# A layer norm's root taken with tokens on partitions, in a fused vision block with experts

## What was changed

The variance is now taken with tokens on partitions: for each of the 4 tiles of a chunk the squares are the stationary operand and one column of the constant is moved, which gives 98 partitions x 4 columns. ScalarE scales it and adds epsilon (98x4), GpSimd raises it to the power -0.5 (98x4), and PE spreads each column over 128 partitions and 98 tokens by a product of the broadcast column with the identity, into the bank that the variance had. ScalarE copies the centred values out of their bank, and VectorE multiplies them with the spread root, and by -1, in one operation. Ln, Exp and Square on ScalarE and the two correction operations on VectorE are gone for this norm.

```diff
@@ TAIL, PE and the orders of the turns
-                ("variance", 3), ("sum", 0), ("gates", 0), ("scale", 1), ("norm", 3), ("upper", 3), ...
+                ("variance", 3), ("sum", 0), ("gates", 0), ("spread", 3), ("scale", 1), ("norm", 3), ("upper", 3), ...
             def variance_out(c):
                 pe.wait_ge(sq_ready[2], c + 1)
-                pe.matmul(b_var[:, 0:CW], c_(C_MEAN, P), sq[:, 0, :], start=True, stop=True).then_inc(var_mm[2], 1)
+                for t in range(TILES):
+                    last = pe.matmul(b_var[0:PW, t:t + 1], sq[:, 0, t * PW:(t + 1) * PW], c_(C_MEAN, 1), start=True, stop=True)
+                last.then_inc(var_mm[2], 1)
+
+            def spread_out(c):
+                pe.wait_ge(rtok_ready, c + 1)
+                for t in range(TILES):
+                    last = pe.matmul(b_var[:, t * PW:(t + 1) * PW], rtok[:, t:t + 1].to_broadcast([PW, P]), c_(C_IDENT, PW, PW),
+                                     start=True, stop=True)
+                last.then_inc(spread_mm, 1)
...
                     if u == 2:
                         variance_out(r)
+                    if u == 3:
+                        spread_out(r)
...
-            between = {15: lambda: centre_out(2), 17: lambda: router_logits(1)}
+            between = {15: lambda: centre_out(2), 16: lambda: spread_out(2), 17: lambda: router_logits(1)}
@@ ScalarE
             def deviation_out(c):
                 act.wait_ge(var_mm[2], c + 1)
-                act.activation(logvar[:, 0, :], b_var[:, 0:CW], ACT.Ln, bias=c_(C_EPS, 1), scale=2.0).then_inc(logvar_ready[2], 1)
-                act.wait_ge(logvar_ready[2], c + 1)
-                act.activation(rstd[:, 0, :], logvar[:, 0, :], ACT.Exp, scale=-0.5).then_inc(rstd_ready[2], 1)
-                act.wait_ge(rstd_ready[2], c + 1)
-                act.activation(rstd2[:, 0, :], rstd[:, 0, :], ACT.Square).then_inc(rstd2_ready[2], 1)
+                act.activation(vareps[:, :], b_var[0:PW, 0:TILES], ACT.Identity, bias=c_(C_EPS, 1, PW), scale=2.0).then_inc(vareps_ready, 1)
+
+            def take_centred(c):
+                act.activation(x2flat[:, bass.ds(c * CW, CW)], b_cen[:, 0:CW], ACT.Copy).then_inc(centred_ready, 1)
...
                     if u == 2:
                         deviation_out(r)
+                        take_centred(r)
@@ VectorE
             def norm_out(c):
-                dve.wait_ge(rstd2_ready[2], c + 1)
-                dve.scalar_tensor_tensor(rstd2[:, 0, :], b_var[:, 0:CW], EPS / 2, rstd2[:, 0, :], ALU.add, ALU.mult).then_inc(refine_step[2], 1)
-                dve.wait_ge(refine_step[2], 2 * c + 1)
-                dve.scalar_tensor_tensor(rstd[:, 0, :], rstd2[:, 0, :], -1.5, rstd[:, 0, :], ALU.add, ALU.mult).then_inc(refine_step[2], 1)
-                dve.wait_ge(refine_step[2], 2 * c + 2)
-                dve.tensor_tensor(x2flat[:, bass.ds(c * CW, CW)], b_cen[:, 0:CW], rstd[:, 0, :], ALU.mult).then_inc(norm_ready[2], 1)
+                dve.wait_ge(spread_mm, c + 1)
+                dve.wait_ge(centred_ready, c + 1)
+                at = bass.ds(c * CW, CW)
+                dve.scalar_tensor_tensor(x2flat[:, at], x2flat[:, at], -1.0, b_var[:, 0:CW], ALU.mult, ALU.mult).then_inc(norm_ready[2], 1)
@@ GpSimd
+            pool.memset(mhalf[:, :], -0.5).then_inc(mhalf_ready, 1)
+
+            def root(c):
+                pool.wait_ge(mhalf_ready, 1)
+                pool.wait_ge(vareps_ready, c + 1)
+                pool.tensor_tensor(rtok[:, :], vareps[:, :], mhalf[:, :], ALU.pow).then_inc(rtok_ready, 1)
...
                     fetch(TILES * r + (TILES + 3 + u), TILES + 3 + u)
+                    if u == 2:
+                        root(r)
                     normalise(TILES * r + (TILES + 1 + u), (TILES + 1 + u) % 2)
...
-            tail({..., "upper": lower_x, ...})
+            tail({..., "variance": root, "upper": lower_x, ...})
```

More of the change, by code:

```diff
@@ L103, in build @@
         qbias = sb("qbias", [P, 1])
+        mhalf = sb("mhalf", [PW, TILES])
+        vareps = sb("vareps", [PW, TILES])
+        rtok = sb("rtok", [PW, TILES])
         qT = xenh
@@ L176, in build @@
         var_mm = [sem(f"var_mm{n}") for n in range(3)]
[L177 to L180, removed]
+        logvar_ready = [sem(f"logvar_ready{n}") for n in range(2)]
+        rstd2_ready = [sem(f"rstd2_ready{n}") for n in range(2)]
+        refine_step = [sem(f"refine_step{n}") for n in range(2)]
+        rstd_ready = [sem(f"rstd_ready{n}") for n in range(2)]
         norm_ready = [sem(f"norm_ready{n}") for n in range(3)]
+        mhalf_ready, centred_ready, vareps_ready, rtok_ready, spread_mm = (
+            sem("mhalf_ready"), sem("centred_ready"), sem("vareps_ready"), sem("rtok_ready"), sem("spread_mm"))
         qk_mm, q_ready, k_ready = sem("qk_mm"), sem("q_ready"), sem("k_ready")
@@ L252, in build @@
                 ("gate_up", 0), ("attend", 18), ("project", 3), ("centre", 3), ("choose", 1), ("scale", 0), ("logits", 2),
-                ("variance", 3), ("sum", 0), ("gates", 0), ("scale", 1), ("norm", 3), ("upper", 3), ("gates", 1), ("logits", 3),
+                ("variance", 3), ("sum", 0), ("gates", 0), ("spread", 3), ("scale", 1), ("norm", 3), ("upper", 3), ("gates", 1), ("logits", 3),
                 ("choose", 2), ("admit", 0), ("choose", 3), ("gate_up", 1), ("scale", 2), ("scale", 3), ("hidden", 0), ("gates", 2),
@@ L480, in _ @@
                 for u in range(TILES):
-                    attend(TILES * r + (FIRST + u), FIRST + u, (lambda: centre_out(r)) if u == 2 else None)
+                    attend(TILES * r + (FIRST + u), FIRST + u, {2: lambda: centre_out(r)}.get(u))
                     if u == 1:
@@ L557, in start_sum @@
                 pe.matmul(b_sum[c][:, 0:CW], zeros[:, :], bandk[0:1, :], start=True, stop=True).then_inc(down_mm, 1)
-            between = {15: lambda: centre_out(2), 17: lambda: router_logits(1)}
+            between = {15: lambda: centre_out(2), 16: lambda: spread_out(2), 17: lambda: router_logits(1)}
             tail({"logits": router_logits, "attend": lambda n: attend(n, n, between.get(n)),
-                  "project": project_out, "centre": centre_out, "variance": variance_out, "gates": gates_by_expert,
+                  "project": project_out, "centre": centre_out, "variance": variance_out, "spread": spread_out, "gates": gates_by_expert,
                   "gate_up": shared_gate_up, "sum": start_sum})
@@ L744, in _ @@
             tail({"logits": take_logits, "attend": last_turns, "centre": squares_out, "choose": exponentials_logits,
-                  "variance": deviation_out, "upper": upper_x, "gates": take_gT,
+                  "variance": lambda c: (deviation_out(c), take_centred(c)), "upper": upper_x, "gates": take_gT,
                   "hidden": shared_hidden})
@@ L1069, in last_turns @@
                     normalise(n - 1, (n - 1) % 2)
-            tail({"fetch": lambda n: fetch(n, n), "attend": last_turns, "upper": lower_x, "choose": chosen_exp, "scale": gates,
+            tail({"fetch": lambda n: fetch(n, n), "attend": last_turns, "variance": root, "upper": lower_x, "choose": chosen_exp, "scale": gates,
                   "hidden": lambda c: gated(c, c, half[:, :], c < 2)})
```

## What the kernel has to compute

```python
def _layernorm(x, axis=-1, eps=1e-05):
    m = jnp.mean(x, axis=axis, keepdims=True)
    v = jnp.var(x, axis=axis, keepdims=True)
    return (x - m) / jnp.sqrt(v + eps)

h = _L0_tok_ref(x, ...)                # patches @ W_patch, embeddings, a norm, @ W_out: [32, 49, 128]
h = h + _L0_attn_ref(_layernorm(h), ...)   # 8 heads, a banded bias, softmax, output projection
h = h + _L0_ffn_ref(_layernorm(h), ...)    # router, top 6 of 64 experts, 2 shared experts
# _L0_ffn_ref
router_logits = jnp.einsum('bsd,ed->bse', x, router_w) + bias
shared_out = silu(x @ shared_w_gate) * (x @ shared_w_up) @ shared_w_down / 2
topk_p, topk_i = jax.lax.top_k(jax.nn.softmax(router_logits), 6)
# each expert: silu(x @ w_gate) * (x @ w_up) @ w_down, weighted by its gate, up to its capacity
```

## The kernel as it stood

| what | value |
|---|---|
| median time | 359.16 us |
| the profiled execution | 358.9 us, its span 357.1 us |
| PE, PEld busy | 325.7 us (91%), 274.3 us (77%) |
| VectorE (DVE) busy | 236.8 us (66%) |
| ScalarE (ACT) busy | 207.7 us (58%) |
| GpSimd (POOL) busy | 265.3 us (74%) |
| 95 to 110 us: PE, DVE, ACT, POOL busy | 12.94, 9.78, 10.38, 8.36 us |
| 110 to 125 us: PE, DVE, ACT, POOL busy | 11.32, 11.04, 5.78, 5.77 us |

### Profiler output for the unedited kernel

How to read it: one execution, slowest core, us unless ns; L and a number is a source line. 1 busy time by engine, 2 the same in 40 slices (tenths; PEclk the granted TensorE clock), 3 DMA queues, 4 the chain that set the end, 5 groups by cost and what they waited for, 6 DMA issues and landing times.

```text
span 357.1 us, 7184 instructions
## 1 busy us (share of the span) xinstructions
PE 325.7 (91%) x1862; PEld 274.3 (77%) x1862; DVE 236.8 (66%) x472; ACT 207.7 (58%) x488; POOL 265.3 (74%) x296
## 2 busy tenths in 40 slices
PE   3999878988888759899999999999999999999994
PEld 2543436766656548799999999999999999999992
DVE  0224788767756897666766766676676677667665
ACT  1117765775774455565666666566566656656662
POOL 2000358987663456799999999999999999999992
PEclk9999999999999759999999999999999999999999
DMA  8930000010000015895655655756645646546102
GB/s 301 383 98 2 0 0 2 2 45 0 2 2 0 1 40 148 217 223 135 170 149 140 179 128 145 182 120 156 175 119 169 166 122 178 148 133 179 45 0 90
DMA packets 15596, 40.12 MB, mean 112 GB/s; under 512 B 2136, under 2 KB 11360, under 8 KB 15584
## 3 DMA queue, kind: packets, MB, share of 16 engines
q1 hardware_dynamic: 15584, 39.98, 41.1%
HBM read 38.76 MB, written 1.20 MB: 112 GB/s over the span
## 4 chain that ended last, share of the span: by engine, by line
POOL 29%; PE 19%; issue 18%; DVE 13%; ACT 10%; DMA 3%; SPq 3%; POOLq 2%; ACTq 1%; DVEq 1%
POOL hid L1049 23%; DVE prod L908 5%; POOL wl L1007 4%; ACT act_g L726 4%; PE bank L345 3%; DMA pat<-patches 3%; SPq L315 2%; PE bank L410 2%; PE bank L441 2%; PE bank L419 2%; ACT wh L634 2%; PE bank L430 1%; PE bank L464 1%; PE bank L376 1%; DVE rstd L803 1%
## 5 line engine op out<-in xcount | busy, mean ns | idle before, releaser
L1049 POOL TENSOR_TENSOR hid<-prod,pat 128x392 f32<-128x392 f32 x128 | 145.8, 1159 | 14.5 <-DVE prod L908 12.9
L914 DVE TENSOR_TENSOR hidl<-hid,hidh 128x392 fp32r<-128x392 f32 x132 | 92.4, 700 | 64.0 <-ACT hidh L732 64.0
L732 ACT ACTIVATE hidh<-hid 128x392 fp32r<-128x392 f32 x132 | 69.5, 526 | 69.1 <-POOL hid L1049 68.9
L523 PE MATMUL bank<-x2h,wh 128*128 128x392 f32 x264 | 94.1, 357 | 0.7 <-ACT logits L710 0.5
L525 PE MATMUL bank<-x2h,wl 128*128 128x392 f32 x264 | 91.1, 345 | 0.0
L524 PE MATMUL bank<-x2l,wh 128*128 128x392 f32 x264 | 91.0, 345 | 0.0
L908 DVE TENSOR_TENSOR prod<-bank,act_g 128x392 f32<-128x392 f32 x132 | 73.4, 556 | 2.6 <-ACT act_g L726 2.4
L726 ACT ACTIVATE act_g<-bank 128x392 f32<-128x392 f32 x132 | 64.6, 489 | 15.2 <-PE bank L525 12.8
L523 PEld LDWEIGHTS bank<-x2h,wh 128*128 128x128 f32 x264 | 50.3, 191 | 5.3 <-issue 0.7
L524 PEld LDWEIGHTS bank<-x2l,wh 128*128 128x128 f32 x264 | 50.6, 192 | 0.0
L525 PEld LDWEIGHTS bank<-x2h,wl 128*128 128x128 f32 x264 | 50.4, 191 | 0.0
(11 more groups left out here) (125 smaller groups left out, 408.4 us busy)
## 6 DMA issues: line engine op xcount, KB each, us to landing
pat<-gate_scratch SPq DMA_DIRECT2D x60, 392.0 KB, 5.2
wraw<-experts SPq DMA_DIRECT2D x33, 192.0 KB, 2.4
pat<-patches SPq DMA_DIRECT2D x3, 1176.0 KB, 11.9
pat<-gate_scratch SPq DMA_DIRECT2D x16, 98.0 KB, 2.8
pat<-patches SPq DMA_DIRECT2D x2, 588.0 KB, 4.7
out<-xman SPq DMA_DIRECT2D x4, 196.0 KB, 2.1
wts<-weights SPq DMA_DIRECT2D x1, 691.0 KB, 6.5
cst<-consts SPq DMA_DIRECT2D x1, 520.5 KB, 6.7
```

Source lines behind the costliest of these rows:

```text
L523: pe.matmul(b[:, 0:CW], wh[:, hs, a:a + P], x2h[:, c, :], start=True, stop=False)
L732: act.activation(hidh[:, c, :], hid[:, c % 2, :], ACT.Copy).then_inc(hidh_ready, 1)
L914: dve.tensor_tensor(hidl[:, c, :], hid[:, c % 2, :], hidh[:, c, :].bitcast(F32), ALU.subtract).then_inc(hidl_ready, 1)
L1049: pool.tensor_tensor(hid[:, c % 2, :], prod[:, c % 2, :], gate, ALU.mult).then_inc(hid_ready, 1)
```

## On the chip

The edit cost 1.9% of the run time.

The changed kernel took 362.92 to 369.93 us in six runs, median 367.48 us, against 359.13 us; a second set of four runs gave 367.74 to 371.40 us, median 370.29 us, against 359.90 us. The ratios are 1.0189 (95% interval 1.0128 to 1.0251) and 1.0263 (1.0208 to 1.0319): slower. Both medians lie far beyond the forecast 360.9 us and its range; the fastest run, 362.92 us, lies at the range's upper end of 362.9.

The account below looks back on a forecast made before the run. PE's order was taken to set the pace in most of attention, the norm itself only in chunk 3. Terms 1.8 + 0.7 - 0.8 = +1.7 us gave 360.9 us, range 358.7 to 362.9.

Parts of the forecast that it names:

- forecast 1.7 us: Whole kernel: net slowdown, summed as 1.8 us for two loop passes, +0.7 for chunk 2, -0.8 for chunk 3.
- That it would be slower, because TensorE waits for GpSimd's root in the loop: Chunks 0 and 1: root queued behind the xpair copy, spread starts near 92.9; 1.8 us for two passes; slower 0.65.
- The forecast of 0.9 us for each of the two passes: Loop, chunks 0 and 1: part of the scores' slip hidden, later transposes and value products late; 0.9 us each pass.
- the root was taken for 0.35 us: GpSimd's root in the loop, behind the xpair copy ending at 92.52: about 0.35 us.
- the spread, taken for 0.9 us: PE's four small fp32 products, likened to the router's eight pieces at 0.84 us: 0.9 us.
- the next scores slipped: Loop: the next scores, which started at 91.85 before the change, slip by 1.9 us behind the spread.
- That the clock stays as it was: Whole kernel: the prediction does not mention the clock and gives no size or chance for a change in it.
- That chunk 2 costs 0.7 us: Chunk 2: the spread stands in a stretch that PE fills, +0.9 us less small relief, say +0.7.
- That the variance costs what it did: PE's variance product in the new form: about the same cost as before, 0.88 us.
- That chunk 3 gains 0.7 to 0.8 us: Chunk 3, norm as the path from 116.08 to 120.51: product now ends at 119.8, -0.7 to -0.8 us, which stays.
- That the freed VectorE time brings nothing in the loop: Loop: normalised x still comes at about 94.4, so VectorE's two freed operations bring nothing there.
- The rival that hoped for more there: Loop: freed VectorE time starts softmax earlier, hiding the spread; about 0.5 us each pass, 358.1 us; no own chance given.

## Afterwards

### Why the prediction missed the size, and what made the kernel slower

The main cause of the measured outcome is TensorE's clock: the changed kernel brings it down to half rate in stretches where TensorE sets the pace. The stretch from chunk 0's centre product to chunk 3's normalised x took 45.59 us before. With the same late root, but a wide variance and the clock at full rate throughout, it took 2.2 us more, near the forecast 1.7 us; in the trace of the changed kernel's 371.4 us run it took 11.9 us more. The changed kernel took 367.48 us (362.92 to 369.93), and 370.29 us in a second set, where the kernel before took 359.13 and 359.90 us. With the variance alone put back from eight thin pieces to one wide product the kernel took 363.21 us; with the root in the loop taken one place earlier on GpSimd and nothing else changed, 360.03 us, with four of ten runs at 363.7 to 367.4; with both, 359.35 us (ratio 0.9986, 0.9973 to 0.9999). So nearly all of the loss comes from two details, the late root and the thin variance, and they make each other worse: together they cost 10.9 us, where the late root alone cost 3.9 and the thin variance alone 0.7 in the median. The wide variance was measured on another chip than the thin one; the kernel before took the same time on both within 0.1 us.

- **That it would be slower, because TensorE waits for GpSimd's root in the loop: right, and the size at full rate right partly by luck.** TensorE waited 1.45 and 1.44 us. The forecast of 0.9 us for each of the two passes is what wait and spread cost at full rate: with the wide variance, in a trace without a cold stretch in the loop, the passes were 0.95 and 0.94 us longer than before. But the root was taken for 0.35 us, a size that no row gave, and measured 1.01 us; the spread, taken for 0.9 us, measured 1.13. So the next scores slipped by 2.6 us in the second pass, not by 1.9, and more of the slip was hidden than the forecast allowed.
- **That the clock stays as it was: never said, but every term stood on it, and this is the step that failed: the fall of the clock was put at nothing without a reason.** The terms used full-rate durations, and no term or rival had a price for a fall. In the first pass the wait was followed by about 3.3 us at half rate, and the pass took 2.43 us more than before instead of 0.95. With the root taken twice, waits of 2.4 us were followed by a fall in both passes, and the kernel took 374.74 us. The Trainium skill says (TensorE: Matmul & The Clock Gate, Part 1) that a clock gate in front of the array follows how busy TensorE has been of late. The falls behind these waits agree with it; the fall in chunk 2, with TensorE busy without a gap, is not explained by the busy time that the profile shows. Nor is the wait enough by itself: waits of 1.45 us brought the clock down in the first pass and not in the second, and with the wide variance the same waits brought it down in neither.
- **That chunk 2 costs 0.7 us: too high for the work, far too low for the clock.** In traces with a warm clock there it cost 0.25 to 0.33 us, although the spread took 0.87 us on the chain. In the slow trace the clock fell at about 111 us, stayed down to about 148 us, and chunk 2 took 18.03 us instead of 13.71, chunk 3 13.37 instead of 8.94. That is 8.8 of the 11.9 us by which the stretch from chunk 0's centre product to chunk 3's normalised x grew in that trace. The wait for the root is not needed for it: with TensorE spreading a constant, and the loop as fast as before, the clock fell at about 106 us, ahead of chunk 2's spread, and chunk 2 took 17.53 us.
- **That the variance costs what it did: right by its duration and wrong by its effect.** Eight pieces moving one column each took 0.85 us on the chain against 0.93 us for the wide product. But with the root early none of 12 runs with the wide product passed 360.41 us, while with the thin one four of ten passed 363 us; with the root late the wide runs ended at 364.54 us and the thin ones reached 371.40.
- **That chunk 3 gains 0.7 to 0.8 us: wrong.** ScalarE's and VectorE's five operations did go from this path (2.8 us by durations of 0.53 to 0.59 us), but the addition of epsilon, a root of 1.02 us and a spread took their place, and the root and the spread, put at 0.35 and 0.9 us, were together 0.9 us longer than that. With the clock warm the stretch took 8.91 us against 8.94 us: nothing gained. In the fastest run of the changed kernel the spread met the fallen clock, took 2.04 us on the chain instead of 1.15, and the stretch was 0.86 us longer; it was the same in the fastest run with the root taken early.
- **That the freed VectorE time brings nothing in the loop: right.** In the second pass TensorE ended the spread at 97.37 us and VectorE, idle for 2.60 us, could only follow. Even with no wait for the root at all, the passes took 9.93 and 12.99 us against 9.96 and 12.98. The rival that hoped for more there gave 358.1 us, which was itself below the stated range of 358.7 to 362.9.

The rival that the cost is TensorE's added work falls: with every spread in place, the root early and the variance wide, that whole stretch took 45.45 us against 45.59. Not settled is why the thin variance brings the clock down although TensorE shows busy without a gap (2.00 of 2.00 us in the two windows around the fall), whether the spreads of the loop take part (chunk 2's own came behind the fall), and why the fall comes only in some runs. Nor is it settled why, with the thin variance, more runs were long with no wait for the root at all (eight of ten above 362 us) than with a wait of 0.26 us (four of ten). For each kernel there are one or two traces; in the other runs the fall is read from the mean clock alone.

### What to carry to other kernels

Work moved off a slack engine into small operations can put a new wait on the engine that sets the pace; ask first where in the helping engine's order the new operation stands, since here one place earlier gave back most of the loss. Give TensorE's clock a term of its own: when a change adds a wait to a stretch where TensorE sets the pace, or swaps a wide product for thin ones of the same duration, price the stretch behind it at half rate as a rival. When runs of one kernel spread by 2%, compare each run's mean clock before comparing engines.

### What the runs showed of the hardware that was not expected

- GpSimd's power of 98x4 values took 1.01 us every time, while its copy of 128x98 values took 0.27 us and a product of 98x256 took 0.61. So the small size of the tile did not make the root cheap. How much of the 1.01 us is the power itself is open, as no run here put another operation on the same 98x4 tile.
- TensorE's clock fell while TensorE was busy without a gap, as the profile counts it, and stayed down for about 37 us in that run (111 to 148 us), against 14 us in the kernel before. A high busy share did not mean a safe clock.
- Waits of 1.45 and 1.44 us in two passes of the same loop, in the same run, had different results: about 3.3 us at half rate behind the first, none behind the second. With the variance as one wide product, waits of 1.45 and 1.44 us at the same places brought no fall at all.
